# The state space layer in five groups, its constants in the last group, and a mixture whose up product is turned

### Which function is being tuned?

```python
# state space layer: x holds C (8 channels, 256 heads, 64 states, complex)
dA = (1.0 + dtA / 2) / (1.0 - dtA / 2)                    # 256 x 64, complex
C_term = C * B[None]
V = jnp.exp(jnp.log(dA)[:, :, None] * jnp.arange(L))      # powers of dA, L = 256
K = 2.0 * jnp.einsum('chn,hnl->chl', C_term, V).real
...
# mixture: 2048 tokens of 256, 8 experts, hidden 1024, the best 2 of 8
gate_scores = softmax(einsum('btc,ce->bte', x, Wg) + bg)
h = relu(einsum('btc,ech->bteh', x, W1) + b1)
expert_out = einsum('bteh,ehc->btec', h, W2) + b2
topk_scores, topk_idx = top_k(gate_scores, 2)
out = sum(take_along_axis(expert_out, topk_idx) * softmax(topk_scores))
```

### What was edited?

In the state space layer dA is turned before B times C, and VectorE copies it straight from PSUM. GpSimd computes both halves of B times C, and begins after the squares. The groups are 32, 32, 32, 16 and 16 positions, and the last store is issued by ScalarE. The constants of the main block move into a class whose GpSimd part runs after the last strides and whose VectorE part runs after the last powers; one memset (`v0[1]`) stays at the start of the main block. ScalarE loads its function table at the start of the layer.

In the mixture the chosen expert's W1 is copied by VectorE into one of two buffers, and the up product has W1 as the stationary operand and the tile as the moving one. Its output is the turned hidden layer; the copy out of PSUM and the eight transposes of each tile go. Four PSUM banks hold two tiles.

```diff
+    GROUPS = ((0, 32), (32, 32), (64, 32), (96, 16), (112, 16))
...
@@ gpsimd, state space layer
+            pool.wait_ge(x_loaded, 16 * HF)
+            pool.wait_ge(squares, 8)
             g_.tensor_scalar(bin_[:, :, :, :], bin_[:, :, :, :], 2.0, None, ALU.mult).then_inc(doubled, 1)
             pool.wait_ge(doubled, 1)
-            pool.wait_ge(x_loaded, 16 * HF)
-            s.mark(g_.tensor_tensor(cb_part(0), xr, br, ALU.mult))
-            s.step(g_.tensor_tensor(ct[0][:, :, :, :], xi, bi, ALU.mult))
-            g_.tensor_tensor(cb_part(0), cb_part(0), ct[0][:, :, :, :], ALU.subtract).then_inc(prepared, 1)
+            for i, (u, w, op) in enumerate(((br, bi, ALU.subtract), (bi, br, ALU.add))):
+                s.mark(g_.tensor_tensor(cb_part(i), xr, u, ALU.mult))
+                s.step(g_.tensor_tensor(ct[i][:, :, :, :], xi, w, ALU.mult))
+                g_.tensor_tensor(cb_part(i), cb_part(i), ct[i][:, :, :, :], op).then_inc(prepared, 1)
...
-            pool.wait_ge(squares, 8)
             for g in range(NG):
...
+            consts.by_pool(pool, g_, ident)
@@ vector, state space layer
-            dve.wait_ge(doubled, 1)
-            dve.wait_ge(x_loaded, 16 * HF)
-            s.mark(v.tensor_tensor(cb_part(1), xr, bi, ALU.mult))
-            s.step(v.tensor_tensor(ct[1][:, :, :, :], xi, br, ALU.mult))
-            s.step(v.tensor_tensor(cb_part(1), cb_part(1), ct[1][:, :, :, :], ALU.add))
-            dve.sem_inc(prepared, 1)
-            dve.wait_ge(columns, 5)
+            s.sync()
+            dve.sem_inc(discrete, 1)
             s.mark(v.memset(p8[:, 0, :, 0:1], 1.0))
             s.mark(v.memset(p8[:, 1, :, 0:1], 0.0))
-            s.step(v.tensor_copy(dk[0][:, :, :], dat[:, :, :]))
+            dve.wait_ge(da_turned, 1)
+            s.step(v.tensor_copy(dk[0][:, :, :], ps[4][:, 0:2 * P].rearrange("p (i t) -> p i t", i=2)))
...
+            dve.wait_ge(constants, 2)
+            consts.by_vector(dve, v, ident, weights)
@@ tensor, mixture
+                    pe.wait_ge(sg("w1_now"), i + 1)
+                    if i >= 2:
+                        pe.wait_ge(sg("hT"), FT * (i - 1))
+                    for f in range(FT):
                         for c in range(DC):
-                            last = mm(ps[h][:, :], xtT[:, i % 2, c, :],
-                                      w1[:, bass.ds(expert, 1), c, h * HALF:(h + 1) * HALF],
-                                      start=c == 0, stop=c == DC - 1)
+                            last = mm(ps[2 * (i % 2) + f // KH][:, f % KH * P:(f % KH + 1) * P],
+                                      w1s[:, i % 2, c, f * P:(f + 1) * P],
+                                      xtT[:, i % 2, c, :], start=c == 0, stop=c == DC - 1)
...
-                if i < TILES:
-                    for h in range(2):
-                        pe.wait_ge(sg("raw"), 2 * i + h + 1)
-                        for k in range(KH):
-                            last = tr(ps[2 + h][:, k * P:(k + 1) * P], raw[:, h, k * P:(k + 1) * P], ident[:, :])
-                        last.then_inc(sg("hT_full"), 1)
@@ vector, mixture
+            def take_w1(i):
+                expert = dve.value_load(te[0:1, i:i + 1], min_val=0, max_val=E - 1)
+                if i >= 2:
+                    dve.wait_ge(sg("up_full"), 2 * (i - 1))
+                v.tensor_copy(w1s[:, i % 2], w1[:, bass.ds(expert, 1)].rearrange("p o c f -> p (o c) f"))\
+                    .then_inc(sg("w1_now"), 1)
```

More of the change, by code:

```diff
@@ L97, in __init__, with sb, by_pool, by_vector @@
         w_in(self.gwb[:, :], io["L1_attn_gw"].partition_broadcast(P))
-def s4_tokens(nc, ctx, whole, x, log_dt, inv_a_real, a_imag, b_ri, h0, ident, xs, weights):
+class Constants:
+    PARTS = {"q_hi": (0, 2), "q_lo": (1, 3), "k_hi": (0, 3), "k_lo": (1, 2)}
+    N_POOL, N_ONES = 12, 5
+    def __init__(self, nc, ctx, whole):
+        def sb(name, shape, dt=fp32):
+            return ctx.enter_context(nc.sbuf_tensor(name, shape, dt))
+        self.in_place, self.ready = whole.enter_context(nc.semaphore("c_in_place")), whole.enter_context(nc.semaphore("c_ready"))
+        self.ones_col, self.steps = whole.enter_context(nc.semaphore("c_ones_col")), whole.enter_context(nc.semaphore("c_steps"))
+        self.gp, self.gq = sb("gp", [P, DC, 8, 3]), sb("gq", [P, DC, 8])
+        self.identb = sb("identb", [P, P], bf16)
+        self.mask_s, self.mask_t = sb("mask_s", [P, P], bf16), sb("mask_t", [P, P], bf16)
+        self.mask_g = sb("mask_g", [P, P])
+        self.onesr = sb("onesr", [P, T])
+        self.row_of, self.head_rows = sb("row_of", [P, 32]), sb("head_rows", [P, 2])
+        self.pick = sb("pick", [P, 2, P], f32r)
+        self.spread = {k: sb("spread_" + k, [P, P], f32r) for k in self.PARTS}
+        self.v0, self.vpad = sb("v0", [P, NTB, 8, 64]), sb("vpad", [P, 2, 2, 8, 32])
+        self.mx_hl = sb("mx_hl", [P, 2, 2, P], f32r)
+        self.sd = sb("sd", [P, 2, D])
+    def by_pool(self, pool, g, ident):
+        done = self.in_place
+        g.memset(self.onesr[:, :], 1.0).then_inc(done, 1)
+        g.tensor_copy(self.identb[:, :], ident[:, :]).then_inc(done, 1)
+        g.memset(self.mask_s[:, :], 0.0).then_inc(done, 1)
+        g.memset(self.mask_t[:, :], 0.0).then_inc(done, 1)
+        g.memset(self.mask_g[:, :], 1.0).then_inc(done, 1)
+        g.memset(self.v0[:, :, :, :], 0.0).then_inc(done, 1)
+        g.memset(self.vpad[:, :, :, :, :], 0.0).then_inc(done, 1)
+        g.memset(self.sd[:, :, :], 0.0).then_inc(done, 1)
+        g.memset(self.mx_hl[:, :, :, :].bitcast(fp32), 0.0).then_inc(done, 1)
+        pool.wait_ge(done, 9)
+        g.affine_select(out=self.mask_s[:, :], in_=self.mask_s[:, :], compare_op=ALU.is_ge, fill=NEG,
+                        base=0, pattern=[[-1, P]], channel_multiplier=1).then_inc(done, 1)
+        g.affine_select(out=self.mask_t[:, :], in_=self.mask_t[:, :], compare_op=ALU.is_ge, fill=NEG,
+                        base=0, pattern=[[1, P]], channel_multiplier=-1).then_inc(done, 1)
+        g.affine_select(out=self.mask_g[:, :], in_=self.mask_g[:, :], compare_op=ALU.is_ge, fill=0.0,
+                        base=0, pattern=[[1, P]], channel_multiplier=-1).then_inc(done, 1)
+        g.memset(self.v0[:, :, :, 32:33], 1.0).then_inc(self.ones_col, 1)
+        for buf in range(2):
+            for kt in range(2):
+                g.memset(self.vpad[:, buf, kt, :, 8:9], 1.0).then_inc(self.ones_col, 1)
+        pool.wait_ge(self.ones_col, self.N_ONES)
+    def by_vector(self, dve, v, ident, wt):
+        s = Counted(dve, self.steps)
+        gp, gq, row_of, head_rows = self.gp, self.gq, self.row_of, self.head_rows
+        dve.wait_ge(wt.loaded, 16 * len(wt.loads))
+        wq = wt.wqkv0[:, :, 0:D].rearrange("p c (h k) -> p c h k", h=8)
+        for c in range(DC):
+            s.step(v.tensor_tensor(gp[:, c], wq[:, c, :, 0:3], wt.dirs[:, :, :], ALU.mult))
+            s.step(v.tensor_reduce(gq[:, c, :], gp[:, c], AX.X, ALU.add))
+            s.step(v.tensor_tensor(gq[:, c, :], gq[:, c, :], wt.hsc[:, :], ALU.mult))
+            s.step(v.tensor_tensor(gp[:, c], wt.dirs[:, :, :],
+                                   gq[:, c, :].unsqueeze(2).to_broadcast([P, 8, 3]), ALU.mult))
+            s.step(v.tensor_scalar(wt.wqkv0[:, c, 0:D], wt.wqkv0[:, c, 0:D], 32 ** -0.5, None, ALU.mult))
+            s.step(v.tensor_tensor(wq[:, c, :, 0:3], wq[:, c, :, 0:3], gp[:, c], ALU.add))
+        s.step(v.tensor_scalar(wt.wq1[:, :, :], wt.wq1[:, :, :], 8 ** -0.5, None, ALU.mult))
+        s.mark(v.tensor_reduce(row_of[:, :], ident[:, :].rearrange("p (j r) -> p r j", j=4), AX.X, ALU.add))
+        for k in self.spread:
+            s.mark(v.memset(self.spread[k][:, :].bitcast(fp32), 0.0))
+        s.sync()
+        s.mark(v.tensor_tensor(head_rows[:, :], row_of[:, 0:4:2], row_of[:, 1:4:2], ALU.add))
+        for k, parts in self.PARTS.items():
+            for part in parts:
+                s.mark(v.tensor_copy(self.spread[k][:, :].rearrange("p (h q d) -> p h q d", h=4, q=4)[:, :, part, :],
+                                     row_of[:, :].rearrange("p (h d) -> p h d", h=4)))
+        s.sync()
+        dve.wait_ge(self.in_place, 1)
+        for i in range(2):
+            s.mark(v.tensor_scalar(self.pick[:, i, :], self.onesr[:, 0:P], head_rows[:, i:i + 1], None, ALU.mult))
+        s.sync()
+        dve.sem_inc(self.ready, 1)
@@ L102, in s4_tokens @@
+def s4_tokens(nc, ctx, whole, x, log_dt, inv_a_real, a_imag, b_ri, h0, ident, xs, weights, consts):
     CH, HF, NB, NA = B, T // P, 64, 4
-    HP, NG = P, 4
-    GT = HP // NG
+    HP, GT = P, 32
+    GROUPS = ((0, 32), (32, 32), (64, 32), (96, 16), (112, 16))
+    NG = len(GROUPS)
     M = CH * NA
@@ L107, in s4_tokens, with tokens_of @@
     TI = GT // J
+    def tokens_of(g):
+        return slice(GROUPS[g][0], GROUPS[g][0] + GROUPS[g][1])
     def sb(name, shape, dt=fp32):
@@ L153, in s4_tokens @@
     NLOAD = 4
-    NT = 2 + 2 * CH
+    NT = 2 * CH
     xr, xi = xin[:, :, :, :, 0], xin[:, :, :, :, 1]
```

(151 more changed lines are left out.)

30 lines of the change are left out of this document (13 added, 17 removed).

### What does the profiler show before the change?

How to read it: one execution, slowest core, us unless ns; L and a number is a source line. 1 busy time by engine, 2 the same in 40 slices (tenths; PEclk the granted TensorE clock), 3 DMA queues, 4 the chain that set the end, 5 groups by cost and what they waited for, 6 DMA issues and landing times. The chain is left out here.

```text
span 1492.3 us, 21826 instructions
## 1 busy us (share of the span) xinstructions
PE 1115.6 (75%) x7926; PEld 745.1 (50%) x7926; DVE 695.7 (47%) x1686; ACT 490.5 (33%) x989; POOL 144.6 (10%) x211
## 2 busy tenths in 40 slices
PE   1134977987988888988879886773309999999940
PEld 0022655544764456763547554643306676676630
DVE  6972345664535766457674664243302222222227
ACT  2211232444543533454435442420002323333310
POOL 3741000000000000000000000000160000000035
PEclk9566896986989987899869987975559999999975
DMA  8011010000022000020001100103940101101114
GB/s 259 15 34 48 15 51 22 16 15 1 2 64 70 1 15 15 29 92 1 1 15 63 58 1 15 57 0 135 380 162 22 36 29 36 36 29 36 33 53 127
DMA packets 65480, 77.99 MB, mean 52 GB/s; under 512 B 14961, under 2 KB 57601, under 8 KB 65249
## 3 DMA queue, kind: packets, MB, share of 16 engines
q1 hardware_dynamic: 61040, 63.08, 13.2%
q0 software_dynamic: 4336, 13.50, 2.8%
HBM read 55.86 MB, written 20.71 MB: 51 GB/s over the span
## 5 line engine op out<-in xcount | busy, mean ns | idle before, releaser
L1463 DVE TENSOR_REDUCE mx<-scores_ps 128x4 f32<-128x1024 f32 (+1 forms) x160 | 187.1, 1169 | 140.4 <-PE scores_ps L947 93.4
L1286 ACT ACTIVATE pt<-turned_ps 128x1024 f32<-128x1024 f32 (+1 forms) x160 | 157.9, 987 | 148.3 <-PE turned_ps L969 102.8
L1908 PE MATMUL x_ps<-x_w,x_xtT 128*128 x312 | 143.5, 603 | 0.9 <-ACT x_xtT L1948 0.6
L1919 PE MATMUL x_ps<-x_w,x_hT 128*128 x624 | 141.2, 379 | 2.1 <-ACT x_hT L1963 2.1
L2054 DVE COPY x_raw<-x_ps 128x512 f32<-128x512 f32 x78 | 54.0, 692 | 168.4 <-PE x_ps L1908 168.4
L1963 ACT ACTIVATE x_hT<-x_ps,x_b1c 128x128 f32<-128x128 f32 x312 | 85.0, 383 | 142.0 <-PE x_ps L1926 142.0
L1919 PEld LDWEIGHTS x_ps<-x_w,x_hT 128*128 128x128 f32 x624 | 115.6, 190 | 16.8 <-issue 2.7
L959 PE MATMUL turned_ps<-q,k 32*128 32x256 f32 x512 | 73.7, 363 | 25.4 <-DVE mx L1463 14.7
L897 POOL COPY vpad<-v 128x64 f32<-128x64 f32 x64 | 17.3, 301 | 743.2 <-PE ps L1008 597.5
L959 PEld LDWEIGHTS turned_ps<-q,k 32*128 32x128 f32 x512 | 45.8, 210 | 84.3 <-issue 48.3
L1908 PEld LDWEIGHTS x_ps<-x_w,x_xtT 128*128 128x128 f32 x312 | 57.3, 194 | 59.2 <-issue 59.2
(11 more groups left out here) (360 smaller groups left out, 1991.1 us busy)
## 6 DMA issues: line engine op xcount, KB each, us to landing
wexp<-in_L_ffn_w SPq DMA_DIRECT2D x16, 1024.0 KB, 5.5
x_w<-in_L_ffn_W SPq DMA_DIRECT2D x16, 1024.0 KB, 13.8
x_slots<-s_zero POOLq DMA_DIRECT2D x1, 4992.0 KB, 19.3
x_xt<-x_slots SPq DMA_DIRECT2D x39, 128.0 KB, 2.2
y_slots<-x_y SPq DMA_DIRECT2D x39, 128.0 KB, 1.7
ha<-h SPq DMA_DIRECT2D x16, 256.0 KB, 3.1
h<-s_out SPq DMA_DIRECT2D x32, 64.0 KB, 1.8
x<-hb SPq DMA_DIRECT2D x8, 256.0 KB, 2.5
```

The source lines that it names most:

```text
L1286: sc.activation(pt[v.index // 2 % (PT_RING // 2)][:, :, 0:wide], turned_ps[:, :, 0:wide], ACT.Exp)\
L1463: v.tensor_reduce(mx[:, u.group % 2, 0:blocks, u.n:u.n + 2].rearrange("p b n -> p n b"), scores_ps[:, :, 0:blocks * (P if u.causal else T) ...
L1908: last = mm(ps[h][:, :], xtT[:, i % 2, c, :], w1[:, bass.ds(expert, 1), c, h * HALF:(h + 1) * HALF], start=c == 0, stop=c == DC - 1)
L1919: last = mm(ps[4 + (i - 1) % 2][:, 0:D], hT[:, (i - 1) % 2, f, :], w2[:, bass.ds(last_expert, 1), f, :], start=f == 0, stop=f == FT - 1)
```

### How fast was the old version?

| what | before |
|---|---|
| time, median of 3 | 1494.32 us (1494.07 to 1497.88) |
| profiled execution | 1494.08 us, span 1492.3 us |
| TensorE busy | 1115.6 us, 75% of the span |
| VectorE, ScalarE, GpSimd busy | 695.7, 490.5, 144.6 us |
| state space layer and start of the main block | 0 to 130 us |
| attention layers | 130 to 1030 us |
| routing and scatter of the mixture | 1030 to 1118 us, granted TensorE clock 0.50 |
| its tiles | 1118 to 1436 us; from 1126 to 1418 us TensorE busy 291.68 of 292.00 us, granted clock 1.00 |
| gathering and the last norm | 1436 to 1492 us |

### What did the forecast say?

TensorE was taken to bound the mixture's tiles; in the state space layer VectorE set the pace before the groups, GpSimd's strides after the change. 1494.3 - 35 (mixture) - 16 (state space layer, constants) = 1443 us, 8 in 10 between 1432 and 1460.

### Faster or slower?

The kernel now needs 2.8% less time.

The changed kernel takes 1453.51 us (median of 4; 1449.68 to 1465.55), the kernel before beside it 1496.1 us (median of 4; 1494.07 to 1505.4). The ratio is 0.9717 with a 95% interval of 0.9646 to 0.9789: about 42 us less. The time lies inside the forecast range of 1432 to 1460, about 10 us above its centre.

The account below looks back on a forecast made before the run.

Parts of the forecast that it names:

- the two stretches that the change acts on: Mixture's tiles and state space layer up to the main block's first copy; both on the path to the end, 35 and 16 us less.
- The mixture's term: Mixture's tiles: transposes go, up product stays 3.44 us; 31 to 34 us less over 39 tiles, about 2 more at the last.
- The slower case: Mixture's up product: weight loads of 0.19 us without overlap make up 6.1 us, a tile 9.8, the kernel about 1547; chance 0.07.
- the sum: State space layer and constants: VectorE's first copy of the main block at about 114 us instead of 130.62, 16 us less.
- one step: State space layer: GpSimd needs some 16 us for B times C after the squares; its strides, 11 us a group, become the pace.
- GpSimd's lateness: State space layer before the groups: three VectorE operations of 130 columns no longer run beside GpSimd's B times C; about 7 us.

### Why was the prediction right, and where it was off?

**The main cause: the turned up product takes the eight transposes off TensorE.** TensorE did not rest in the tiles (291.68 of 292.00 us busy before), so what it no longer does comes straight out of the time. A tile fell from 7.98 to 7.24 us, and the stretch from the first scatter to the first gather from 365.6 to 334.8 us. With the mixture's part alone that stretch was 334.1 us, and the kernel took 24 to 26 us less (ratio 0.9825, 0.9769 to 0.9882). That is some 31 of the 46 us by which the two stretches that the change acts on became shorter.

**The mixture's term was sized 4 us too large.** The prediction gave a tile of 7.1 to 7.2 us, and 35 us in all with the last tile; 30.8 came. Passes of 128 columns were to take 0.107 us each, as the old up product's rate gives, if weight loads hide. They took 3.57 / 32 = 0.112 us. The loads hide almost entirely: each lasts 194 ns, and 32 of them fit into 3.57 us. Whether the 0.005 us more a pass come from the loads or from the shorter passes, no run shows. The eight transposes returned 0.87 us a tile, the up product took back 0.13: 28.9 us from the first up product to the last. At the end of the tiles the saving was 3.0 us (from the last up product to the last store 11.07 us instead of 14.10). At their beginning VectorE's first two copies of W1, which were to hide, held up two of GpSimd's scatters, 1.59 and 1.55 us instead of 0.97, which cost 1.2 us.

**The slower case did not come.** The prediction said that the kernel ends slower if the weight loads, 0.19 us each, follow one another, with an up product of 6.1 us; it took 3.57. The Trainium skill, page "TensorE: Matmul & The Clock Gate", section "The mechanism", names a background weight buffer that lets a load be pulled ahead of running matmuls; this trace agrees that loads overlap the passes, with 32 loads of 194 ns in 3.57 us.

**The state space layer: the sum nearly right, one step wrong.** The prediction had VectorE gain 7 us from GpSimd's lateness and 8 from the missing half of B times C and the shorter wait; its squares began 15.6 us earlier (15.00 against 30.63). It then made GpSimd's strides the pace. They were not: VectorE waited once, for 11.2 us, because ScalarE's copy of the first powers stood behind its copies of the late B times C, and then set the pace itself, 14 us a group of 32, while TensorE waited for its powers before every product. The last product's copies began at 104.2 us where 102 was forecast, 4.8 us earlier than before (108.99) and not 7.5. From there to the main block's first copy it took 11.2 us instead of 21.6, so the constants and the end of the layer gave 10.5 us where about 9 were forecast. The first copy came at 115.3 us instead of 114, and the saving up to it was 14.8 to 15.3 us for a forecast of 16: that the sum came so near is partly luck, since one part fell short and the other came over.

**What the lateness is worth.** With B times C begun early again and all else changed, VectorE's first square came 13.3 us later, since operations of 0.2 to 0.3 us lasted 2.4 to 2.9 beside GpSimd's; but the main block's first copy came only 1.8 us later, since VectorE's wait of 11.2 us for ScalarE's copy was gone. The Trainium skill, page "SBUF — State Buffer", section "Who interferes with whom", says that a VectorE instruction with two inputs in SBUF contends with a GpSimd instruction that reads SBUF, and that in its two-port modes VectorE contends with GpSimd, where the one that issues second is blocked for the whole of the other. The trace agrees: 2.90 us beside a GpSimd operation of 2.80 that had begun 0.04 us before, 0.29 us without one.

**The constants' place.** With them back at the start of the main block, the first copy came 6.1 us later (121.48 us). Prepared at the same time, GpSimd held VectorE up: a VectorE operation of 0.34 us took 3.82 beside GpSimd's memsets, and its second instance 1.77 instead of 0.29, together 5.0 of the 6.1 us; the memsets kept their time (1.80 us for the longest).

**Why the time was above the centre.** Of the 51 us forecast (35 in the mixture, 16 in the state space layer), 46 came in the two stretches, and the median fell by 42.6 us (1453.51 against 1496.1) in the first four executions of the changed kernel, by 36.8 (1461.51 against 1498.32) in four more. The rest lies in stretches that vary within one kernel: the main block took 899 and 906 us in two profiles of the kernel before, 893 and 906 in two of the changed one; the gathering took 53.9 and 62.0 us before, 60.5 to 61.9 in all six profiles with some of the change. A long gathering thus comes without the change too. The main block's length followed TensorE's busy time (750.4 us in the changed kernel's shorter one, 762.0 in the longer, for the same matmul records), which points to its clock. With this variation it was partly luck that the first median fell inside the range of 1432 to 1460 us: the second lies 1.5 us above it, and four of the eight executions took more than 1460 us.

**What stays open.** In the state space layer the missing half of B times C, the earlier turning of dA and the groups of 16 were not taken out one by one, so their shares are not shown. The state space layer and the constants alone made the first copy come 15 to 16 us earlier, but that kernel's time fell by only 7.5 us (3 to 12 by its interval), so its executions lost some 8 us elsewhere on average. The short gathering, and with it 8 us, was seen in one profile of the kernel before and in none of the others. Whether a change of the code makes it rarer, two profiles of the kernel before cannot tell.

### What carries over to other kernels?

Where a product is followed by transposes of its result, try to swap the stationary and the moving operand: here the columns streamed stayed the same and the transposes went; 32 passes of 128 columns, each with its own weight load, took 0.13 us more than 8 of 512, where the transposes had cost 0.87. Before an engine is made to wait so that another runs undisturbed, follow what stands behind the waiting work in the other queues: 13 us given to VectorE shrank to 2, because a copy that it needed stood behind the delayed work on ScalarE. Before a profile's stretches are compared, take a second profile of the same kernel: two stretches here differed by 7 and 8 us with no change at all.

### What did the runs show of the hardware?

VectorE was not slowed in proportion to GpSimd's work: most of its operations ended with the GpSimd operations beside them (2.90 us against 2.80, and 3.82 against memsets of 1.80, 0.95 and more in a row), while a reciprocal kept its 0.95 us beside a GpSimd operation of 2.47. GpSimd's scatters grew from 0.97 to 1.59 us beside VectorE's copies of W1. VectorE's operations with one input in PSUM kept their time beside GpSimd (0.69 us for 512 elements). In the main block two executions of one kernel gave TensorE 750.39 and 762.04 us of busy time for the same 5448 records. In the long gatherings VectorE stood still several times for 0.5 to 3.3 us within the same group of operations, with both kernels; what it waited for, the profile does not name.
